# Order of DMAs, sums and projections changed in a kernel of two recurrent blocks and two cross attentions

**Trace summary.** How to read it: one execution, slowest core, us unless ns; L and a number is a source line. 1 busy time by engine, 2 the same in 40 slices (tenths; PEclk the granted TensorE clock), 3 DMA queues, 4 the chain that set the end, 5 groups by cost and what they waited for, 6 DMA issues and landing times.

```text
span 723.9 us, 9358 instructions
## 1 busy us (share of the span) xinstructions
PE 616.4 (85%) x3680; PEld 382.5 (53%) x3680; DVE 465.4 (64%) x583; ACT 290.4 (40%) x428; POOL 222.3 (31%) x249
## 2 busy tenths in 40 slices
PE   4798897789969899898899996988977789878887
PEld 2344445456835556554567763444455467555554
DVE  3526969986656676766144548078699776546664
ACT  2322041133627665556545432311411426456442
POOL 2242864421223222211124418037544211222000
PEclk9899998979979999999899999899999899999999
DMA  8600000000686556530000040000000004666610
GB/s 332 268 1 0 1 0 1 1 0 5 165 225 144 134 132 134 133 68 2 1 1 1 11 176 3 0 1 0 1 0 1 1 4 131 123 152 155 153 36 29
DMA packets 15986, 49.37 MB, mean 68 GB/s; under 512 B 2572, under 2 KB 7310, under 8 KB 13360
## 3 DMA queue, kind: packets, MB, share of 16 engines
q1 hardware_dynamic: 15944, 48.79, 25.2%
HBM read 31.61 MB, written 16.99 MB: 67 GB/s over the span
## 4 chain that ended last, share of the span: by engine, by line
PE 57%; DVE 28%; DMA 6%; ACT 4%; issue 3%; SPq 2%; POOL 0%; DVEq 0%; ACTq 0%
PE PS L730 7%; PE PS L585 6%; PE PS L586 5%; DMA stacks<-mask_rows 5%; DVE mx L1389 4%; PE PS L929 4%; DVE PS L1191 4%; PE PS L885 4%; PE PS L943 3%; PE PS L647 3%; PE PS L843 3%; PE PS L910 3%; PE PS L853 2%; DVE xm L1161 2%; DVE sx L1206 2%
## 5 line engine op out<-in xcount | busy, mean ns | idle before, releaser
L1389 DVE TENSOR_REDUCE mx<-PS 128x2 f32<-128x1024 f32 (+1 forms) x96 | 117.3, 1222 | 65.4 <-PE PS L885 37.8
L1697 ACT ACTIVATE probs<-PS 128x1024 f32<-128x1024 f32 x96 | 98.4, 1025 | 85.0 <-PE PS L910 84.2
L929 PE MATMUL PS<-probs,vp 128*32 128x256 f32 x768 | 52.9, 395 | 0.0
L704 PE MATMUL PS<-vhi,sel 128*128 128x512 f32 x64 | 38.6, 603 | 16.6 <-DVE xc L1206 4.9
L1906 POOL CAST mxs<-mx 128x8 fp32r<-128x8 f32 x32 | 6.2, 192 | 151.0 <-DVE mx L1389 150.9
L1191 DVE TENSOR_TENSOR PS<-PS,kS 128x512 f32<-128x512 f32 x64 | 43.6, 687 | 9.4 <-PE PS L707 9.2
L1835 POOL TENSOR_TENSOR xm<-xm,xaP 128x1024 f32<-128x1024 f32 x20 | 44.7, 2248 | 14.5 <-DVE xm L1161 14.4
L885 PE MATMUL PS<-stacks 49*128 49x512 f32 x128 | 33.2, 514 | 15.1 <-DVE mx L1389 14.6
L910 PE MATMUL PS<-stacks 51*128 51x256 f32 x384 | 41.1, 293 | 5.0 <-ACT probs L1697 4.5
L1843 POOL TENSOR_TENSOR sq<-sq,rr 128x512 f32<-128x512 f32 x16 | 20.4, 1278 | 81.1 <-DVE sq L1206 81.1
L585 PE MATMUL PS<-xm,wr 128*128 128x512 f32 x72 | 37.9, 607 | 5.3 <-DVE xm L1161 4.4
(11 more groups left out here) (207 smaller groups left out, 1380.3 us busy)
## 6 DMA issues: line engine op xcount, KB each, us to landing
stacks<-planes SPq DMA_DIRECT2D x16, 576.0 KB
planes<-split SPq DMA_DIRECT2D x8, 768.0 KB, 3.8
stacks<-planes SPq DMA_DIRECT2D x16, 384.0 KB
planes<-split SPq DMA_DIRECT2D x8, 512.0 KB, 3.2
wa<-in_wa SPq DMA_DIRECT2D x1, 3328.0 KB, 21.3
wr<-in_w SPq DMA_DIRECT2D x3, 1024.0 KB, 6.1
planes<-split SPq DMA_DIRECT2D x24, 128.0 KB, 3.2
planes<-split SPq DMA_DIRECT2D x8, 256.0 KB, 3.9
```

The costliest lines, as they stand in the source:

```text
L704: mm(PS[:, bank, :], R("spread", j), vhi[:, n], start=True, stop=False)
L929: last = mm(PS[32 * h:32 * h + 32, 4, (G % 2) * SEQ:(G % 2 + 1) * SEQ], vp[:, place, block + kt, head * VW:head * VW + 32], probs[:, G % 2 ...
L1389: v.tensor_reduce(out, got, AX_X, ALU.max).then_inc(s.max_ready, 1)
L1697: a(probs[:, G % 2, kk, t].rearrange("p e i q -> p e (i q)"), PS[:, 0:2, :], ACT.Exp)\
```

**Timings so far.**

| what | value |
|---|---|
| median of 3 runs | 727.19 us (725.11 to 728.11) |
| the profiled execution: its own time / its span | 725.96 us / 723.9 us |
| PE busy (share of the span) | 616.4 us (85%) |
| DVE busy | 465.4 us (64%) |
| ACT busy | 290.4 us (40%) |
| POOL busy | 222.3 us (31%) |
| chain that ended last: PE, DVE, DMA | 57%, 28%, 6% |
| second attention, 626 to 692 us: PE busy, share of the DMA engines | 54.95 of 66.00 us, 0.64 |

**Task.**

```python
# recurrent block, L0 and L2 (mixes of the shifted input, five projections, a recurrence, a channel mix)
xxx = tanh((xa + sx * maa_x) @ maa_w1)               # low-rank product
m = einsum('blfd,fdc->blfc', xxx, maa_w2)
xw, xk, xv, xr, xg = (xa + sx * (maa_j + m_j) for each j)
w = exp(-exp(time_decay + tanh(xw @ decay_w1) @ decay_w2))
r, k, v, g = xr @ Wr.T, xk @ Wk.T, xv @ Wv.T, silu(xg @ Wg.T)
s = k v + w s;  out = r (u k v + s)                  # per step of the sequence
...
# attention, L1 (masked, 256 + 256 keys, MLP behind it) and L3 (256 keys)
scores = einsum('bhtd,bhsd->bhts', Q, K) * scale
attn = softmax(where(mask, scores, -inf))
out = einsum('bhts,bhsd->bhtd', attn, V) @ Wo.T
return hidden_states + tanh(gate) * out              # L3
```

**Modification.** In `stack_terms` the mask row is issued ahead of the two reads instead of behind them. In the second attention (`at == 1`) the odd units 3, 5 and 7 are sent and read one step sooner: their send stands right behind the read of the even unit before them. The load of the first weights of the second recurrent block moves from the start of the first attention to before it, behind a wait for `w_ready`. In the second attention the denominators' sums move to the first half of a step and their reciprocals between the row maxima; for batch element 2 the sum moves from step 15 to step 16, and what follows it by a step, save the last output. In the second recurrent block the product for `r` stands ahead of the low-rank product of the second half (`maa1(ly, 1)`). In the first attention one rounding for the MLP stands behind an exponential. GpSimd's conversion of the mask stands behind the projections' additions.

```diff
 UNIT_STEPS = 2
+SENDS, READS, LATE_SENDS = {0: 2, 4: 4, 8: 6}, {1: 2, 2: 3, 5: 4, 6: 5, 9: 6, 10: 7}, {1: 3, 5: 5, 9: 7}
 STACK_UNITS = CH * BATCH
...
             if i == 0:
-                return []
-            tail = {15: [("sum", 2)], 16: [("den", 2, 0), ("den", 2, 1)], 17: [("o", 2, 0, 0), ("o", 2, 0, 1)],
-                    18: [("o", 2, 1, 0), ("o", 2, 1, 1)]}
+                early = {16: [("sum", 2)], 17: [("den", 2, 0), ("den", 2, 1)], 18: [("o", 2, 0, 0), ("o", 2, 0, 1)]}
+                return [("sum", old)] if inside and g == 0 and old >= 0 else early.get(k, [])
+            tail = {18: [("o", 2, 1, 0), ("o", 2, 1, 1)]}
             last = [("dg", k - ATT_STEPS)] if 0 <= k - ATT_STEPS < GROUPS else []
                 return tail.get(k, []) + last
-            rows = {0: [(old >= 0, ("sum", old)), (more, ("q", b + 1, 0)), (more, ("k", b + 1, 0, 0))],
+            rows = {0: [(more, ("q", b + 1, 0)), (more, ("k", b + 1, 0, 0))],
                     1: [(old >= 0, ("den", old, 0)), (old >= 0, ("den", old, 1)), (more, ("q", b + 1, 1)),
...
                 signal, _ = stacked_all(at, n)
-                for e in range(2):
-                    out = stack_rows(at)[64 * e:64 * e + TERM_ROWS, slot:slot + UNIT_STEPS]
-                    sp.dma_start(out.rearrange("p s t x -> p (s t x)").bitcast(F32),
-                                 planes[at][n, :, 64 * e:64 * e + 64].rearrange("a (d q) x -> d a (q x)", q=4))\
-                      .then_inc(signal, 16)
                 if n <= 1:
...
                   .then_inc(signal, 16)
+                for e in range(2):
+                    out = stack_rows(at)[64 * e:64 * e + TERM_ROWS, slot:slot + UNIT_STEPS]
+                    sp.dma_start(out.rearrange("p s t x -> p (s t x)").bitcast(F32),
+                                 planes[at][n, :, 64 * e:64 * e + 64].rearrange("a (d q) x -> d a (q x)", q=4))\
+                      .then_inc(signal, 16)
...
+                if at == 0:
+                    wcut = [0, WOFF["r"], WOFF["o"], WCOLS]
+                    sp.wait_ge(s.w_ready, HALVES)
+                    sp.dma_start(wr[:, 0:wcut[1]], d["w1"][:, 0:wcut[1]]).then_inc(s.ld_w1, 16)
                 sp.wait_ge(s.y_ready, PLANES * (at + 1))
...
                 stack_terms(at, 1)
-                if at == 0:
-
-                    wcut = [0, WOFF["r"], WOFF["o"], WCOLS]
-                    sp.dma_start(wr[:, 0:wcut[1]], d["w1"][:, 0:wcut[1]]).then_inc(s.ld_w1, 16)
                 for k in range(ATT_STEPS):
...
                     n = k // UNIT_STEPS + 2
-                    if n < STACK_UNITS:
+                    if at == 0 and n < STACK_UNITS:
                         if k % UNIT_STEPS == 0:
                             stack_terms(at, n)
+                    if at == 1:
+                        if k in SENDS:
+                            send_terms(at, SENDS[k])
+                        if k in READS:
+                            stack_terms(at, READS[k])
+                        if k in LATE_SENDS:
+                            send_terms(at, LATE_SENDS[k])
                     if at == 1 and k in (10, 14):
...
-                    for stage in (norm1, project, norm1, project, project, norm1, project, project, project):
+                    for stage in (norm1, project, norm1, project, project, norm1, project, project, project, project):
                         next(stage)
...
                         maximum(0)
+                        summed = [sb for sb in range(BATCH - 1) if has(at, k, "sum", sb)]
+                        for sb in summed:
+                            invert(sb, (0,))
                         maximum(1)
+                        for sb in summed:
+                            invert(sb, (1,))
+                            split_inverse(sb)
                         for c in range(CH):
                                 keep_v(vb, 0)
-                        if g == 0 and has(at, k, "sum"):
-                            invert(old, (0, 1))
-                            split_inverse(old)
-                        if g == 3 and has(at, k, "sum"):
-                            invert(old + 1, (0, 1))
-                            split_inverse(old + 1)
                         if has(at, k, "den"):
...
-                    if at == 0 and k == M1_STEP:
-                        mlp_high(0)
                     if at == 0:
                         exponential(0)
+                        if k == M1_STEP:
+                            mlp_high(0)
                         keep_maxima()
...
                 last.then_inc(s.edges_ready, 1)
+                to_end(projections(ly, 0))
                 pool.wait_ge(s.ld_mask, 32 * (ly + 1))
                 gp.tensor_scalar(mask_floats, mask_view(ly), 0, -MASKED, ALU.is_equal, ALU.mult).then_inc(s.aug_ready, 1)
-                to_end(projections(ly, 0))
                 second = projections(ly, 1)
                 recurrence(ly, 1, None, ())
```

**Predicted.** The prediction took TensorE to be kept waiting twice where the change acts, in the second attention and before the second recurrent block's low-rank product. Terms of -3, -2 and -1.5 us took 727.2 us to about 720.5 us, range 713 to 728 us.

**After the run.** Change in run time: +1.8%.

The changed kernel takes 739.77 us (median of four runs, 737.68 to 744.24) where the kernel before took 727.65 us beside it: a ratio of 1.0183, 95% interval 1.0136 to 1.0230. It is slower by 12 us; the profiled span is 738.7 us after 723.9 us.

A forecast was written before the change was run, and what follows sets the result against it.

The forecast's parts named there:

- strongest way to the other side: Second attention, queue strictly in order: six stores hold up the key scores, costing 15.6 us, ending near 735 us; slower: 0.13.
- The second attention: Sending and reading units 3, 5 and 7 a step sooner frees 4.4 us, less 1.5 us for delayed stores: -3 us.
- The mask row ahead of the reads: Stack reads: gains little, since what the mask row no longer adds behind the reads, its issue adds in front.
- r ahead of the low-rank product: Second recurrent block: products for r fill TensorE's 5.21 us gap, some gain lost again at the tanh products: -2 us.
- The end: Last reciprocals, 1.78 us ahead of a maximum on the chain: one half will follow that maximum instead: -1.5 us.
- The rounding behind an exponential: With the earlier weight load, said to lie off the chain or cancel: 0.

**Why the prediction was wrong.**

The forecast was 720.5 us and the time is 739.8 us. As the strongest way to the other side (735 us) it named one of the two mechanisms that did it, the stores behind early sends and reads, and priced that at 15.6 us less 4.4 us freed, 11.2 us; measured are some 11 us. The price is near, in part by luck: it was made of waits alone, but of the 9.3 us that the second attention is longer with the odd units early alone than with neither reordering, 3.8 us are TensorE's busy time at a lower clock. The other mechanism, reads that wait for the fixed rows, stands nowhere in the prediction.

**The second attention, forecast at -3 us.** This step failed. It said that sending and reading the odd units (3, 5 and 7) a step sooner would free 4.4 us of the query scores' wait and that the small stores of the row maxima, standing behind a send or a read, would take 1.5 us of it back. The wait did fall (8.8 to 3.3 us between 626 and 692 us), but the key scores' wait for those stores rose from 0.2 to 9.2 us in the same stretch. A store landed within 1.8 us of its last issue with the way clear, and 4.65 and 5.62 us after it behind an early read, 4.27 us behind an early send. With the odd units alone put back, the ratio to the kernel before fell from 1.0183 to 1.0019; that is one half of the slowdown's cause, some 11 us.

**The mask row ahead of the reads, forecast at about nothing.** This step failed too, through a wait that the prediction did not read. For the first two units the wait for the fixed rows stood between the reads and the mask row. Moving the mask row moved the reads behind that wait: in the second attention those of unit 1 were issued at 617.50 us, after 5.93 us for the fixed rows, instead of right after the fixed rows' issue. The first attention pays as well: from its first to its last maximum it takes 139.2 us in the changed kernel and 136.8 us both before and with the two reorderings put back. With the mask row alone put behind again, the ratio fell from 1.0183 to 1.0051; with it ahead for units 2 to 7 only (and the odd units as before) it was 0.9899, the same as with it behind throughout, 0.9897. That is the other half, some 9 us. For the later units the forecast, that its place gains nothing, held.

**The clock in the second attention, a term that the sum did not have.** The waits cost more than their length. From its first to its last maximum the second attention grew by 18.7 us; TensorE stood still 8.2 us longer and was busy 10.5 us longer (68.98 to 79.49 us) for the same work. Its granted clock there was 0.85, and 0.96 before: after a wait of 3.32 us for a store it was 0.50, the lower of the two levels (1.2 of 2.4 GHz), for the next 4.3 us. With both reorderings put back the attention takes 82.71 us with 70.33 us busy at 0.94.

The main cause of the outcome is therefore these two reorderings of SyncE's DMAs together, each about half: they make TensorE wait, and it then works at a lower clock. With both put back and all else kept, the kernel took 719.6 us, ratio 0.9897, 20 us less than as changed. That remainder gained 8 us (727.5 to 719.6 us), where 3.5 us were forecast for it, in these parts:

**r ahead of the low-rank product, forecast at -2 us.** Right in its direction, mis-sized. The projections that follow (TensorE's product behind the decay's tanh) began at 460.54 us before and at 456.62 us after, though a norm ahead of them began 1.48 us later after (430.74 and 432.22 us): 5.4 us gained. The products for r filled the gap, and they also kept TensorE's clock up. In these windows (from the left: stretch, length, busy times of PE, PEld, DVE, ACT and POOL with the number of instructions in brackets, then the granted clock) the low-rank product of the changed kernel, from 451.3 us in the second line, ran at the full clock; the third line is the kernel before:

```profile
445.20:451.30 6.10, 5.39 (x12) 2.19 (x12) 6.03 (x3) 0.00 (x0) 6.01 (x3) 1.00 0.00 0
451.30:454.90 3.60, 3.58 (x8) 1.44 (x8) 0.00 (x0) 0.00 (x0) 2.02 (x1) 1.00 0.00 0
...
450.90:456.20 5.30, 5.29 (x7) 2.17 (x8) 0.00 (x0) 0.00 (x0) 0.00 (x0) 0.50 0.00 0
```

Before, after 5.21 us of standing still, it ran from 450.9 to 456.2 us at a granted clock of 0.50, the lower of the two levels (1.2 of 2.4 GHz). This second gain was missing in the sum.

**The end, forecast at -1.5 us.** About right. In the kernel with both reorderings put back, the second maximum of step 15 came 4.33 us earlier than before, and the two of step 16, the last ones, 6.91 and 5.92 us earlier: 1.6 to 2.6 us gained. Up to the end of the span 1.0 us of it is left (29.5 us from that maximum of step 15 before, 28.5 us here).

**The rounding behind an exponential, forecast at 0.** In the changed kernel the delay of TensorE against the kernel before fell from 4.0 to 1.5 us around that step: from the last maximum of the first attention (340.99 us) to a product of the MLP (362.32 us) it took 21.3 us, and 23.9 us before. With both reorderings put back it took 21.3 us as well, so some 2.5 us were gained here. That the rounding gained them is not shown; no run isolates it.

**What to carry to other kernels.**

When a bulk transfer is moved ahead in the order in which one engine issues DMAs, list what small transfer stands behind it in the new order and when its reader needs it: here bulk that was a step early made a store of 1.8 us take 4 to 6 us, on a step that had no slack. When one statement is moved past another, look at the waits that stand between the two, since they move to the other side as well. An idle gap of TensorE costs more than its length where the clock falls with it, so a new wait costs twice, and filling one with independent products pays twice.

**What the runs showed of the hardware that was not expected.**

- Small stores issued by ScalarE, in a queue of their own with bulk in the other queue, still took up to 5.40 us, where one with no bulk just ahead of it took 1.8 us; giving the stores their own queue brought the ratio only from 1.0183 to 1.0112.
- After a gap of 5.21 us TensorE's granted clock was 0.50 for the next 5.3 us; with the gap filled to 0.70 us it was 1.00. Waits of TensorE for small stores, 12.1 us in the second attention where there had been 0.2, came with a clock of 0.85 there instead of 0.96.
